# A first 3x3 convolution as minimal filtering along the row, two outputs from four products

### What is the reference?

```python
def layer0(x, ...):                      # group norm and self-attention over 4096 pixels
    h = group_norm(x, norm_w, norm_b)
    q, k, v = split(einsum('bchw,dc->bdhw', h, qkv_w) + qkv_b)
    attn = softmax(einsum('bcn,bcm->bnm', q, k) * C ** -0.5, axis=-1)
    return x + project(einsum('bnm,bcm->bcn', attn, v))

def layer1(x, ...):                      # x: 4 x 128 x 64 x 64, float32
    y = conv2d(x, w1)                    # 128 -> 128 channels, 3x3, padding 1: the convolution that is changed
    out = relu(batchnorm(y, g1, b1))
    offsets = conv2d(out, w_off) + b_off # 18 channels
    out = batchnorm(deform_conv(out, offsets, w2), g2, b2)
    return relu(out + x)

layer1(layer0(x))
```

### Which lines change?

For each pair of neighbouring outputs in a row, four products take the place of six: the inputs d0 - d2, d1 + d2, d2 - d1 and d1 - d3 meet the weights g0, (g0 + g1 + g2) / 2, (g0 - g1 + g2) / 2 and -g2 (the program's orders and signs differ slightly). GpSimd makes the combined weights in twelve steps during the attention of the first image, and the combined inputs (`VF`) unit by unit. ScalarE and VectorE split these 4 x 256 values a unit into high and low parts. TensorE runs 4 products x 3 rows x 3 matmuls of 256 columns into two PSUM banks. ScalarE copies one product to SBUF, VectorE forms the sum and the difference of the middle products, adds them to the outer ones into `Y`, and takes the statistics from `Y`. Some buffers move or shrink to make room: the rows of `vT_hi` are 130 wide in place of 132, and `attn_rows` has one buffer in place of two.

```diff
...
-        ZT = sb_in(ctx, "zeros_f16", [128, 768], F16)
         CNT = sb_in(ctx, "pass_counts", [1, 6], I32)
-        HIGH = sb_in(ctx, "offset_high", [128, GPI, NOFF], F32)
+        WGh = sb_in(ctx, "conv1_w_hi", [128, 3, 3, C], F16)
+        WGl = sb_in(ctx, "conv1_w_lo", [128, 3, 3, C], F16)
...
-        XC = sb_in(l1a, "x1_rows", [128, 4, 512], F32)
         PDh = sb_in(l1a, "padded_hi", [128, HH + 2, WW + 2], F16)
         PDl = sb_in(l1a, "padded_lo", [128, HH + 2, WW + 2], F16)
-        HT = sb_in(l1a, "h1_rows", [128, 4, 512], F32)
-        OE = sb_in(l1a, "offset_rows", [128, 2, 512], F32)
-        OR = sb_in(l1a, "offset_parts", [128, B * 32, 2 * NOFF], F32)
+        l1d = ExitStack()
+        HT = sb_in(l1d, "h1_rows", [128, 4, 512], F32)
+        OE = sb_in(l1d, "offset_rows", [128, 2, 512], F32)
+        OR = sb_in(l1d, "offset_parts", [128, B * 32, 2 * NOFF], F32)
+        l1d.close()
+        l1e = ExitStack()
+        XC = sb_in(l1e, "x1_rows", [128, 4, 8, WW + 2], F32)
+        VF = sb_in(l1e, "conv1_in", [128, 2, 4, 8, WW // 2], F32)
+        VH = sb_in(l1e, "conv1_in_hi", [128, 4, HH + 2, WW // 2], F16)
+        VL = sb_in(l1e, "conv1_in_lo", [128, 4, HH + 2, WW // 2], F16)
+        S1 = sb_in(l1e, "conv1_copy", [128, 2, 256], F32)
+        EO = sb_in(l1e, "conv1_pair", [128, 2, 2, 256], F32)
+        l1e.close()
...
-                    after(sp, "clo", b * NCH + (rb - 3))
-                    sp.dma_start(XC[:, rb % 4, :], x1_dram[b, :, 512 * rb:512 * rb + 512]).then_inc(s_xc[rb % 4], 16)
+                    after(sp, "vf", b * NCH + (rb - 3))
+                    rows = x1_dram[b, :, 512 * rb:512 * rb + 512].rearrange("c (r w) -> c r w", w=WW)
+                    sp.dma_start(XC[:, rb % 4, :, 1:WW + 1], rows).then_inc(s_xc[rb % 4], 16)
...
+                if b == 0 and phase == T_H and (t - T_H) * CPT + j < 12:
+                    conv1_weights((t - T_H) * CPT + j)
+
+            def conv1_weights(k):
+
+                g = WF[:, W_1:W_2].rearrange("p (d y c) -> p d y c", d=3, y=3)
+                new = WF[:, W_2:W_2 + TAPS * C].rearrange("p (n d c) -> p n d c", n=3, d=3)
+                half = WF[:, 0:3 * C].rearrange("p (d c) -> p d c", d=3)
+                after(po, "wg", k)
+                if k == 0:
+                    op = po.tensor_scalar(new[:, 0], g[:, :, 2], -1.0, None, ALU.mult)
+                elif k == 1:
+                    op = po.tensor_tensor(half, g[:, :, 0], g[:, :, 2], ALU.add)
+                elif k == 2:
+                    op = po.tensor_scalar(half, half, 0.5, None, ALU.mult)
+                elif k == 3:
+                    op = po.tensor_scalar(g[:, :, 1], g[:, :, 1], 0.5, None, ALU.mult)
+                elif k == 4:
+                    op = po.tensor_tensor(new[:, 1], half, g[:, :, 1], ALU.add)
+                elif k == 5:
+                    op = po.tensor_tensor(new[:, 2], half, g[:, :, 1], ALU.subtract)
+                elif k < 9:
+                    op = po.tensor_scalar(WGh[:, k - 6], new[:, k - 6], 1.0, None, ALU.mult)
+                elif k < 12:
+                    op = po.tensor_tensor(WGl[:, k - 9], new[:, k - 9], WGh[:, k - 9], ALU.subtract)
+                op.then_inc(s["wg"], 1)
...
+            po.wait_ge(s_pz, 10)
+
+            def conv1_in(b, rb):
+
+                n = b * NCH + rb
+                po.wait_ge(s_xc[rb % 4], (b * 2 + (rb // 4 + 1)) * 16)
+                after(po, "clo", n - 1)
+                xc = XC[:, rb % 4, :, :]
+                ends = [xc[:, :, k:k + WW].rearrange("p r (i e) -> p e r i", e=2) for k in (0, 1, 2)]
+                po.tensor_tensor(VF[:, rb % 2, 0:2, :, :], ends[0], ends[2], ALU.subtract)
+                po.tensor_tensor(VF[:, rb % 2, 2, :, :], ends[1][:, 0], ends[1][:, 1], ALU.add)
+                po.tensor_tensor(VF[:, rb % 2, 3, :, :], ends[1][:, 1], ends[1][:, 0], ALU.subtract).then_inc(s["vf"], 1)
+
+            with po.Fori(0, B) as b:
+                for rb in range(NCH):
+                    conv1_in(b, rb)
+            after(po, "bs", B * NCH)
+            po.memset(OE[:, :, :], 0.0)
...
-            def conv1_out(m, bank):
+            act.wait_ge(s_pz, 10)
+            def conv1_hi(b, rb):
+                n = b * NCH + rb
+                after(act, "vf", n + 1)
+                after(act, "cv", b * NCH + (min(rb + 2, NCH) - NCH))
+                act.activation(VH[:, :, 1 + 8 * rb:9 + 8 * rb, :], VF[:, rb % 2, :, :, :], ACT.Copy).then_inc(s["chi"], 1)
+
+            def conv1_copy(m, rb):
 
                 after(act, "cv", m + 1)
-                act.activation(Y[:, :, :].rearrange("p b n -> p (b n)")[:, bass.ds(m * 512, 512)], PS[:, bank, :],
-                               ACT.Copy).then_inc(s["ye"], 1)
+                after(act, "eo", 2 * m - 2)
+                act.activation(S1[:, rb % 2, :], PS[:, 2 * (rb % 4) + 1, 0:256], ACT.Copy).then_inc(s["m1"], 1)
 
             def conv1_image(b, first):
                 for rb in range(NCH):
-                    act.wait_ge(s_xc[rb % 4], (b * 2 + (rb // 4 + 1)) * 16)
-                    after(act, "cv", b * NCH + (min(rb + 2, NCH) - NCH))
-                    act.activation(PDh[:, 1 + 8 * rb:9 + 8 * rb, 1:WW + 1],
-                                   XC[:, rb % 4, :].rearrange("p (r w) -> p r w", w=WW), ACT.Copy).then_inc(s["chi"], 1)
+                    conv1_hi(b, rb)
                     if rb >= 2 or not first:
-                        conv1_out(b * NCH + (rb - 2), (rb - 2) % 4)
+                        conv1_copy(b * NCH + (rb - 2), (rb - 2) % NCH)
 
             conv1_image(0, True)
             with act.Fori(1, B) as b:
                 conv1_image(b, False)
             for m in (B * NCH - 2, B * NCH - 1):
-                conv1_out(m, m % 4)
+                conv1_copy(m, m % NCH)
...
-            def conv1_stats(m, bank):
+            ve.wait_ge(s_pz, 10)
+            link(ve.tensor_scalar(HIGH[:, :, :], low, float(HH + 1), None, ALU.add))
+            def conv1_lo(b, rb):
+                after(ve, "chi", b * NCH + (rb + 1))
+                rows = slice(1 + 8 * rb, 9 + 8 * rb)
+                ve.tensor_tensor(VL[:, :, rows, :], VF[:, rb % 2, :, :, :], VH[:, :, rows, :], ALU.subtract).then_inc(s["clo"], 1)
+
+            def conv1_pair(m, rb):
+
+                after(ve, "m1", m + 1)
+                m2 = PS[:, 2 * (rb % 4) + 1, 256:512]
+                ve.tensor_tensor(EO[:, rb % 2, 0, :], m2, S1[:, rb % 2, :], ALU.add).then_inc(s["eo"], 1)
+                ve.tensor_tensor(EO[:, rb % 2, 1, :], S1[:, rb % 2, :], m2, ALU.subtract).then_inc(s["eo"], 1)
+
+            def conv1_y(m, rb):
+
+                after(ve, "eo", 2 * m + 2)
+                y = Y[:, :, :].rearrange("p b n -> p (b n)")[:, bass.ds(m * 512, 512)].rearrange("p (r i e) -> p e r i", i=WW // 2, e=2)
+                m03 = PS[:, 2 * (rb % 4), :].rearrange("p (e r i) -> p e r i", e=2, i=WW // 2)
+                eo = EO[:, rb % 2, :, :].rearrange("p e (r i) -> p e r i", i=WW // 2)
+                ve.tensor_tensor(y, m03, eo, ALU.add).then_inc(s["ye"], 1)
+
+            def conv1_stats(m):
                 after(ve, "ye", m + 1)
                 bs = BS[:, bass.ds(m, 1), :].rearrange("p a n -> p (a n)")
-                ve.bn_stats(bs, PS[:, bank, :]).then_inc(s["bs"], 1)
+                ve.bn_stats(bs, Y[:, :, :].rearrange("p b n -> p (b n)")[:, bass.ds(m * 512, 512)]).then_inc(s["bs"], 1)
 
             def conv1_image(b, first):
                 for rb in range(NCH):
-                    after(ve, "chi", b * NCH + (rb + 1))
-                    w = (slice(None), slice(1 + 8 * rb, 9 + 8 * rb), slice(1, WW + 1))
-                    ve.tensor_tensor(PDl[w], XC[:, rb % 4, :].rearrange("p (r w) -> p r w", w=WW), PDh[w],
-                                     ALU.subtract).then_inc(s["clo"], 1)
+                    n = b * NCH + rb
                     if rb >= 2 or not first:
-                        conv1_stats(b * NCH + (rb - 2), (rb - 2) % 4)
+                        conv1_pair(n - 2, (rb - 2) % NCH)
+                    conv1_lo(b, rb)
+                    if rb >= 2 or not first:
+                        conv1_y(n - 2, (rb - 2) % NCH)
+                    if rb >= 3 or not first:
+                        conv1_stats(n - 3)
 
             conv1_image(0, True)
             with ve.Fori(1, B) as b:
                 conv1_image(b, False)
             for m in (B * NCH - 2, B * NCH - 1):
-                conv1_stats(m, m % 4)
+                conv1_pair(m, m % NCH)
+                conv1_stats(m - 1)
+                conv1_y(m, m % NCH)
+            conv1_stats(B * NCH - 1)
...
+            after(pe, "wg", 12)
             with pe.Fori(0, B) as b:
                 for rb in range(NCH):
                     after(pe, "clo", b * NCH + min(rb + 2, NCH))
                     after(pe, "ye", b * NCH + (rb - 3))
-                    after(pe, "bs", b * NCH + (rb - 3))
-                    for k in range(TAPS):
-                        dx, dy = divmod(k, 3)
```

(68 more changed lines are left out.)

### What did one profiled run look like?

One profiled execution on the slowest core, in us unless ns is written; L12 is line 12 of the kernel. 1 busy time (PEld: TensorE's weight loads), 2 busy tenths in 40 slices (PEclk: granted clock), 3 DMA queues, 4 the chain that ended last, 5 costly groups with the idle time before them and its releaser, 6 DMA issues.

```text
span 2740.4 us, 75649 instructions
## 1 busy us (share of the span) xinstructions
PE 2560.5 (93%) x27501; PEld 1987.3 (73%) x27501; DVE 1927.5 (70%) x3808; ACT 1818.0 (66%) x2963; POOL 954.6 (35%) x940
## 2 busy tenths in 40 slices
PE   4999999999999999999999999899887899999993
PEld 2777777777777777777777777344443799998993
DVE  6778877788877788877777777222343687777776
ACT  4778777778877778877777777111332776666664
POOL 1333333333333333333333333000010766565651
PEclk9999999999999999999999999999999899999997
DMA  2544554445554445444444444531111443333336
GB/s 76 124 92 95 96 110 92 97 93 95 94 115 91 96 93 94 94 84 90 96 95 95 95 95 92 180 130 55 38 42 42 147 120 115 117 108 113 112 108 246
DMA packets 645533, 278.30 MB, mean 102 GB/s; under 512 B 568736, under 2 KB 628640, under 8 KB 636960
## 3 DMA queue, kind: packets, MB, share of 16 engines
q1 hardware_dynamic: 645280, 274.84, 42.8%
HBM read 98.76 MB, written 41.68 MB: 51 GB/s over the span
## 4 chain that ended last, share of the span: by engine, by line
PE 86%; SPq 6%; issue 3%; DVE 2%; DMA 1%; ACT 1%; POOL 0%; DVEq 0%; POOLq 0%; ACTq 0%
PE psum L937 16%; PE psum L938 16%; PE psum L939 16%; PE psum L976 8%; PE psum L978 8%; PE psum L977 8%; PE psum L962 8%; SPq L277 6%; PE psum L1103 5%; DMA final<-x_scratch 1%; PE psum L1007 1%; DMA probsT_dma_lo<-probs_lo 0%; DMA constants<-consts 0%; ACT probs L426 0%; DVE neg_max L633 0%
## 5 line engine op out<-in xcount | busy, mean ns | idle before, releaser
L329 POOL TENSOR_TENSOR probs_lo<-probs,probs_hi 128x512 f16<-128x512 f32 x512 | 593.1, 1158 | 1085.8 <-ACT probs_hi L429 1085.8
L633 DVE TENSOR_REDUCE neg_max<-psum 128x1 f32<-128x1024 f32 x512 | 627.1, 1225 | 319.3 <-PE psum L939 318.8
L426 ACT ACTIVATE probs<-psum,exp_bias 128x1024 f32<-128x1024 f32 x512 | 570.7, 1115 | 193.3 <-DVE exp_bias L635 162.2
L937 PE MATMUL psum<-k_hi,q_hi 128*128 128x512 f16 x1024 | 388.6, 380 | 6.2 <-DVE vT_lo L747 4.0
L938 PE MATMUL psum<-k_lo,q_hi 128*128 128x512 f16 x1024 | 388.8, 380 | 0.0
L939 PE MATMUL psum<-k_hi,q_lo 128*128 128x512 f16 x1024 | 388.6, 379 | 0.0
L976 PE MATMUL psum<-vT_hi,probsT_dma_hi 128*128 128x129 f16 x2048 | 375.0, 221 | 5.2 <-DMA probsT_dma_lo<-probs_lo 5.2
L978 PE MATMUL psum<-vT_hi,probsT_lo 128*128 128x129 f16 x2048 | 374.7, 219 | 0.0
L976 PE MATMUL psum<-vT_hi,probsT_hi 128*128 128x129 f16 x2048 | 374.7, 221 | 0.0
L977 PE MATMUL psum<-vT_lo,probsT_hi 128*128 128x128 f16 x2048 | 374.7, 218 | 0.0
L978 PE MATMUL psum<-vT_hi,probsT_dma_lo 128*128 128x129 f16 x2048 | 374.6, 219 | 0.0
(11 more groups left out here) (158 smaller groups left out, 5852.8 us busy)
## 6 DMA issues: line engine op xcount, KB each, us to landing
xt_windows<-xt_scratch SPq DMA_DIRECT2D x192, 320.0 KB
xt_scratch<-zeros_f SPq DMA_DIRECT2D x28, 576.0 KB, 4.0
x_image<-x SPq DMA_DIRECT2D x4, 2048.0 KB, 8.9
probsT_dma_hi<-probs_hi SPq DMA_TRANSPOSE x512, 2.4
probsT_dma_lo<-probs_lo SPq DMA_TRANSPOSE x512, 2.5
x_residual<-x SPq DMA_DIRECT2D x128, 64.0 KB, 2.1
x_scratch<-x_out SPq DMA_DIRECT2D x128, 64.0 KB, 1.8
x_rows<-x_scratch SPq DMA_DIRECT2D x32, 256.0 KB, 3.0
```

The lines of the kernel that those rows point to most:

```text
L329: po.tensor_tensor(PHl[:, j, :], P[:, j, 0:512], PHh[:, j, :], ALU.subtract).then_inc(s["pl"], 1)
L426: act.activation(P[:, j, :], sc, ACT.Exp, bias=NB[:, par, j:j + 1]).then_inc(s["exp"], 1)
L633: ve.tensor_reduce(NM[:, par, j:j + 1], sc, AX.X, ALU.max, negate=True).then_inc(s["mx"], 1)
L937: pe.matmul(dst, lh, rh, start=start, stop=False)
```

### What were the times without the change?

| | before |
|---|---|
| time, median of 3 runs | 2742.9 us (2742.06 to 2745.78) |
| time of the profiled execution | 2742.25 us |
| its span | 2740.4 us |
| TensorE busy | 2560.5 us (93%) |
| VectorE busy | 1927.5 us (70%) |
| ScalarE busy | 1818.0 us (66%) |
| GpSimd busy | 954.6 us (35%) |
| first matmul of the first convolution | 1724.07 us from the start of the span |
| mean granted TensorE clock over the span | 0.977 |

### What was expected?

TensorE was taken to set the first convolution's pace, with a closed loop between engines added. Terms -64 + 77 + 3.3 + 1.9 = +18, with slow clock +20 us, gave 2763 us, between 2752 and 2790; slower 0.82.

### What happened to the run time?

Slower: a run takes 0.55% more time than it did.

The changed kernel is slower: 2758.68 us median (2754.82 to 2764.32, 4 runs) against 2744.05 us (2742.06 to 2745.78, 4 runs) beside it, a ratio of 1.0055 with a 95% interval of 1.0035 to 1.0075, that is +14.6 us. A third of the first convolution's columns is gone, and the stage has become longer.

A forecast was written before the change was run, and what follows sets the result against it.

The forecast's parts named there:

- Fewer columns: First convolution on TensorE: 1152 matmuls of 256 columns at 0.109 us, 126 us in all, 64 us less.
- 27 stops of 2.85 us: First convolution: TensorE waits after units for drain, copy, pair operations, subtraction and restart; 77 us more.
- A later start of the first matmul: Before the first convolution: GpSimd's three combinations and the doubled splits start TensorE 3.3 us later.
- A longer tail: End of the first convolution: pair, strided sum and one more statistics operation add 1.9 us.
- The clock: First convolution: a little more slow clock takes +18 to +20 us; upward risk that stops of 2.85 us lower it too.

### Why was the prediction right, and what it left out?

The forecast was 2763 us, and the kernel took 2758.7, against 2744.05 before. The main cause was foreseen: the change makes the engines take turns. VectorE does the pair sums of unit n-2 before it splits unit n, which TensorE needs for its unit n-1, so TensorE stands still after nearly every unit, 68.0 us in the profile. With the split put ahead of the sums, and nothing else, the kernel took 2681.2 us, 77 us less, and those waits were gone. In that order the change is a gain of 2.2% (ratio 0.9779, the some 12 us of the last point below included).

Step by step:

- **Fewer columns, forecast as 64 us less.** With the stops taken away, the 1152 matmuls of 256 columns ran from 1728.97 to about 1859.5 us, 130.5 us, against 190.7 us before (1724.07 to 1914.79): 60 us less. The price of half a 512-column matmul held, at 0.11 us. Of the 4 us that are missing, 2 are a slow start, 20 matmuls 0.21 us apart, which the 126 us of the forecast did not hold; the other 2 are twelve short gaps between matmuls.
- **27 stops of 2.85 us, forecast as 77 us more.** The terms written for a stop add up to 2.79 us and not to 2.85, which would be 75 us. In the trace units began 6.66 us apart (1782.33, 1788.99, 1795.65) where their 36 matmuls take 3.94 us, so a stop is 2.72 us from the place where the next matmul could have started. The parts missed in both directions: from that place until ScalarE's copy began it was 0.28 us in place of 0.2, until the first matmul 0.12 in place of 0.26. The whole stage took 205.2 us against 130.5 without stops, 75 us more, some 72 of them the stops (the 68.0 us of waits, and the time between that place and the last matmul's end). When ScalarE's copy and the sums were released half a unit earlier, the stops shrank by 53.5 us and the kernel took 2693.3 us, which shows the same loop from another side.
- **A later start of the first matmul, forecast as 3.3 us.** It was 4.6 and 5.0 us in two traces. The missing part is visible at the start: on the way to the first matmul, GpSimd's combination of 256 elements took 1.59 us and VectorE's split 1.56 us where they met, and 0.61 and 1.22 us where they did not, 1.3 us in all.
- **A longer tail, forecast as 1.9 us.** From the last matmul's end to the aggregation it was 3.2 us against 1.4, 1.8 us more.
- **The clock.** The risk that stops of this length lower it for good did not come: its mean was 0.96 and 0.95 in the stage, 0.99 before. After three of the 27 stops of one trace 14 matmuls ran 0.21 us apart, at a granted clock of 0.50, and that cost some 4 us, not tens.
- **Left out: what the change does to code that it does not touch.** The sum ended with the stage. Up to the first batch norm's statistics the kernel lost 21 and 24 us in two traces, where +20 was forecast, but the deformable convolution took 551.4 and 549.6 us in place of 562.4 and 563.0. TensorE's six stops at the turn of that loop had become shorter, 19.8 us in place of 28.2, because the longer program ahead of it moved the loop: each of these stops holds one 16 KB packet of instructions in place of two. When 71 matmuls of one column were put into the kernel before at a place where TensorE idles, its loop moved about as far, its stops held one packet too and fell to 19.0 us, the stage to 549.8 and the kernel by 8.2 us. So the total came out as +14.6 us and not as +20: the loop between the engines costs what was forecast or a little more, and an accident of code placement pays part of it back. That the total came within 5 us of the forecast is in part this luck; without the gain it would have been some 10 us higher, still inside the range of 2752 to 2790 us.

### What carries over to other kernels?

When a change puts a step behind the matmuls that must be done before the next ones can be fed, write down each engine's list and follow one unit around: if an engine that prepares unit n first finishes unit n-2, and the matmuls lag by one, there is no overlap left, and busy shares do not show it. Here exchanging two calls was worth 77 us of 2759. Compare stage by stage before believing a difference of half a per cent: an untouched loop of 562 us changed by 2% with the length of the program ahead of it, and a copy of the kernel before, lengthened by idle instructions, shows how much of a result that is.

### What did the runs show of the hardware?

**The turn of a loop.** The same loop of TensorE stopped for 28.2 and 27.8 us in total at its six jumps back in two traces of the kernel before, and for 19.0 to 19.9 us in five traces in which its code lay further along by the length of some 71 matmuls; the longest single stop was 6.7 against 4.6 to 5.2 us. In all 12 stops of before two 16 KB packets of the instruction queue begin (in the stop or less than 0.6 us ahead of it), in all 30 of the others one; the longest stop of each of the seven traces is one whose packets began 1.4 us or more after TensorE had stopped. The mean granted clock over that stage was 0.96 in both traces of before, and 0.97 and 0.98 in the others. The Trainium skill, in "Runtime: NRT & Kernel Launch", section "Instruction fetch mechanics", says that a taken branch whose target is not in what the engine has at hand makes it wait for a fetch. The stops at the jumps, with the packets in them, agree with that. The records do not say for which engine a packet was fetched, so that these are TensorE's own is inferred from their times.

**GpSimd and VectorE in each other's way.** At the start of the first convolution, after, GpSimd's third operation for a unit and VectorE's split overlap. GpSimd's rows, then VectorE's (start us, us):

```profile
1721.91 0.61 POOL L402 TENSOR_TENSOR conv_in<-x_rows 128x256 f32<-128x256 f32 x1
...
1723.72 0.61 POOL L401 TENSOR_TENSOR conv_in<-x_rows 128x256 f32<-128x256 f32 x1
1724.30 1.59 POOL L402 TENSOR_TENSOR conv_in<-x_rows 128x256 f32<-128x256 f32 x1
...
1727.43 1.59 POOL L402 TENSOR_TENSOR conv_in<-x_rows 128x256 f32<-128x256 f32 x1
...
1737.52 1.05 POOL L400 TENSOR_TENSOR conv_in<-x_rows 128x512 f32<-128x512 f32 x1 [6.33 <-DVE conv_in_lo L844]
```

```profile
1723.85 1.56 DVE L844 TENSOR_TENSOR conv_in_lo<-conv_in,conv_in_hi 128x1024 f16<-128x1024 f32 x1 [5.71 <-ACT conv_in_hi L532]
1727.01 1.55 DVE L844 TENSOR_TENSOR conv_in_lo<-conv_in,conv_in_hi 128x1024 f16<-128x1024 f32 x1 [1.59 <-ACT conv_in_hi L532]
...
1736.23 1.22 DVE L844 TENSOR_TENSOR conv_in_lo<-conv_in,conv_in_hi 128x1024 f16<-128x1024 f32 x1
1737.37 0.68 DVE L859 TENSOR_TENSOR y_then_z<-psum,conv_pair 128x512 f32<-128x512 f32 x1
```

Alone they take 0.61 and 1.22 us, together 1.59 and 1.56. GpSimd's operation at 1723.72, which already ran when the split began, kept its 0.61 us; the one that began during the split was lengthened. In the four traces of the changed program and of its two variants, all nine of GpSimd's combinations that took over 1.2 us began while a split ran. The split reads both of its inputs from SBUF. VectorE's sum of a PSUM bank and an SBUF tile, 0.68 us at 1737.37, did not slow GpSimd's combination of 512 elements beside it, 1.05 us at 1737.52 as elsewhere. The Trainium skill, in the "GPSIMD Engine Reference", section "Specifications", says that GpSimd shares its SBUF interfaces with VectorE and contends with instructions that have two SBUF inputs; both rows agree.
